# Where VectorE turns an expert's up and gate weights in a macaron block of two MoE passes and attention

## The diff under test

In VectorE's program the turns of up move from the end of an expert's first tile to a place right behind that tile's `mid`, and the turns of gate move behind the `mid` of its second tile (a third entry of `switch` is read for this). The running sums of the tile before are added ahead of the low parts of the middle (`middle_lo`), and in a first tile so are the low parts of down. ScalarE makes the high parts of down ahead of the middle's. The sync engine's order of loads follows the new order of turns.

```diff
                 link(nc.vector.scalar_tensor_tensor(same[:, 1:TILES], ...))
+                link(nc.vector.memset(same[:, 0:1], 0.0))
...
-            def by_switch(eng, t, body):
+            def by_switch(eng, t, body, third=False):
...
+                e_before = eng.value_load(self.switch[0:1, bass.ds(t.n - 1, 1)], min_val=0, max_val=OLD)
+
+                def not_down(e):
+                    when(eng, e_before < E, lambda: body(e, None, e_before), lambda: body(e, None))
...
 (sync engine)
-                def expert(e, e_next):
+                def expert(e, e_next, e_after):
                     if keeps:
-                        load_after(GATE, e, DOWN, e)
-                        load_after(UP, e, UP, e_next)
                         load_after(DOWN, e, GATE, e_next)
                         sp.dma_start(kept_rows(e), turned_gd[:]).then_inc(down_moved, 16)
+                        load_after(UP, e_next, UP, e_after)
+                        load_after(GATE, e_next, DOWN, e_next)
                     else:
-                        load_after(GATE, e, GATE, e_next)
-                        load_after(UP, e, UP, e_next)
                         sp.wait_ge(lo_done[GATE], e * PAIRS + PAIRS)
                         sp.dma_start(turned_gd[:], kept_rows(e)).then_inc(down_moved, 16)
+                        load_after(UP, e_next, UP, e_after)
+                        load_after(GATE, e_next, GATE, e_after)
...
 (ScalarE)
                         if e_down is None:
                             if e_next is not None:
                                 hi(GATE, e_next)
-                            middle(e_next)
+                                act.wait_ge(gu_done, t.n + 1)
+                                hi(UP, e_next)
+                            middle()
                         else:
-                            middle()
                             if not first:
                                 act.wait_ge(down_done, t.n)
                             hi(DOWN, e_down)
+                            middle()
...
 (VectorE; middle_lo is now m_lo and turn_x alone)
-                        if not first:
-                            accumulate(t.n - 1)
...
-                    def body(e_next, e_down):
-                        if not last:
-                            x_parts(At(t.n + 1, None, 1 - t.par))
-                        if e_down is None:
-                            if e_next is not None:
-                                lo(GATE, e_next)
-                            middle()
-                            if e_next is not None:
-                                lo(UP, e_next)
-                            middle_lo()
-                            if e_next is not None:
-                                turn(DOWN, e_next)
-                        else:
-                            middle()
-                            middle_lo()
-                            if first:
-                                turn(DOWN, 0)
-                            lo(DOWN, e_down)
-                            turn(GATE, e_down + 1)
-                            turn(UP, e_down + 1)
-                            if e_next is not None:
-
-                                lo(GATE, e_next)
-                                lo(UP, e_next)
-                                turn(DOWN, e_next)
+                    def body(e_next, e_down, e_before=None):
+                        if not last:
+                            x_parts(At(t.n + 1, None, 1 - t.par))
+                        if e_next is not None and e_down is None:
+                            if e_before is not None:
+                                turn(GATE, e_before + 1)
+                            lo(GATE, e_next)
+                            middle()
+                            lo(UP, e_next)
+                            accumulate(t.n - 1)
+                            middle_lo()
+                            turn(DOWN, e_next)
+                            return
+                        middle()
+                        if e_before is not None:
+                            turn(GATE, e_before + 1)
+                        if first:
+                            turn(DOWN, 0)
+                        if e_down is not None:
+                            turn(UP, e_down + 1)
+                        if not first:
+                            accumulate(t.n - 1)
+                        if e_down is not None:
+                            lo(DOWN, e_down)
+                        middle_lo()
+                        if e_next is not None:
+                            turn(GATE, e_down + 1)
+                            lo(GATE, e_next)
+                            lo(UP, e_next)
+                            turn(DOWN, e_next)
```

More of the change, by code:

```diff
@@ L670, in by_switch @@
                 e_next, e_down = switch_at(eng, t.n + 1), switch_at(eng, t.n)
+                if not third:
+                    when(eng, e_next < E,
+                         lambda: when(eng, e_down < E, lambda: body(e_next, e_down), lambda: body(e_next, None)),
+                         lambda: when(eng, e_down < E, lambda: body(None, e_down), lambda: body(None, None)))
+                    return
+                e_before = eng.value_load(self.switch[0:1, bass.ds(t.n - 1, 1)], min_val=0, max_val=OLD)
+                def not_down(e):
+                    when(eng, e_before < E, lambda: body(e, None, e_before), lambda: body(e, None))
                 when(eng, e_next < E,
-                     lambda: when(eng, e_down < E, lambda: body(e_next, e_down), lambda: body(e_next, None)),
-                     lambda: when(eng, e_down < E, lambda: body(None, e_down), lambda: body(None, None)))
+                     lambda: when(eng, e_down < E, lambda: body(e_next, e_down), lambda: not_down(e_next)),
+                     lambda: when(eng, e_down < E, lambda: body(None, e_down), lambda: not_down(None)))
             block = ctx.enter_context(nc.Block())
@@ L688, in kept_rows @@
                     return rows[e] if isinstance(e, int) else rows[bass.ds(e, 1)].rearrange("o p w -> (o p) w")
-                def expert(e, e_next):
+                def expert(e, e_next, e_after):
                     if keeps:
-                        load_after(GATE, e, DOWN, e)
-                        load_after(UP, e, UP, e_next)
                         load_after(DOWN, e, GATE, e_next)
                         sp.dma_start(kept_rows(e), turned_gd[:]).then_inc(down_moved, 16)
-                    else:
-                        load_after(GATE, e, GATE, e_next)
-                        load_after(UP, e, UP, e_next)
+                        load_after(UP, e_next, UP, e_after)
+                        load_after(GATE, e_next, DOWN, e_next)
+                    else:
                         sp.wait_ge(lo_done[GATE], e * PAIRS + PAIRS)
                         sp.dma_start(turned_gd[:], kept_rows(e)).then_inc(down_moved, 16)
-                with sp.Fori(0, E - 1) as j:
-                    expert(j, j + 1)
-                expert(E - 1, E - 1)
+                        load_after(UP, e_next, UP, e_after)
+                        load_after(GATE, e_next, GATE, e_after)
                 if keeps:
+                    load_after(GATE, 0, DOWN, 0)
+                    load_after(UP, 0, UP, 1)
+                else:
+                    load_after(GATE, 0, GATE, 1)
+                    load_after(UP, 0, UP, 1)
+                with sp.Fori(0, E - 2) as j:
+                    expert(j, j + 1, j + 2)
+                expert(E - 2, E - 1, E - 1)
+                if keeps:
+                    load_after(DOWN, E - 1, GATE, E - 1)
+                    sp.dma_start(kept_rows(E - 1), turned_gd[:]).then_inc(down_moved, 16)
                     sp.wait_ge(down_moved, E * 16)
+                else:
+                    sp.wait_ge(lo_done[GATE], E * PAIRS)
+                    sp.dma_start(turned_gd[:], kept_rows(E - 1)).then_inc(down_moved, 16)
+                sp.wait_ge(nat_in[GATE], E * 64 + 64)
             @block.gpsimd
@@ L851, in tile, with middle @@
                     first = isinstance(t.n, int) and t.n == 0
[L853 to L856, removed]
+                    def middle():
                         act.wait_ge(mt_done, t.n + 1)
@@ L980, in body @@
                             lo(DOWN, e_down)
+                        middle_lo()
+                        if e_next is not None:
                             turn(GATE, e_down + 1)
-                            turn(UP, e_down + 1)
-                            if e_next is not None:
-                                lo(GATE, e_next)
-                                lo(UP, e_next)
-                                turn(DOWN, e_next)
-                    by_switch(dve, t, body)
+                            lo(GATE, e_next)
+                            lo(UP, e_next)
+                            turn(DOWN, e_next)
@@ L991, in _ @@
+                    by_switch(dve, t, body, third=True)
                 used = used_count(dve)
```

## What the kernel has to compute

```python
def moe(x):                                   # 32 experts, 4 of them per token, 4096 tokens of 1024
    xs = x[tok_sorted]                        # rows sorted by expert
    g = ragged_dot(xs, gate_weight.T, group_sizes)     # 1024 -> 512
    u = ragged_dot(xs, up_weight.T, group_sizes)       # 1024 -> 512
    o = ragged_dot(silu(g) * u, down_weight.T, group_sizes)   # 512 -> 1024
    return zeros.at[tok_sorted].add(o * flat_weight[perm])
x = x + 0.5 * moe(layernorm(x))
x = x + attention(layernorm(x))
x = x + 0.5 * moe(layernorm(x))
```

## Where the time went without the edit

| | |
|---|---|
| time, median of 3 (us) | 7508.1 (7495.86 to 7508.26) |
| the profiled execution: its time, its span (us) | 7489.16, 7487.5 |
| busy share: PE, DVE, ACT, POOL | 92%, 57%, 31%, 25% |
| mean granted TensorE clock | 0.962 |
| first MoE pass | from about 205 to 2790 us of the span |
| second MoE pass | from about 5005 to 7480 us |

### Its profile

The page is one execution under the profiler, slowest core; times in us unless marked ns, Lnnn a source line. Parts: engine busy times, 40 slices in busy tenths (PEclk is TensorE's granted clock), DMA queues, the critical chain, the costliest instruction groups (busy, mean ns, idle before and its releaser), DMA issues. The chain is left out here.

```text
span 7487.5 us, 109772 instructions
## 1 busy us (share of the span) xinstructions
PE 6864.5 (92%) x32880; PEld 5469.7 (73%) x32881; DVE 4244.2 (57%) x5782; ACT 2323.5 (31%) x3591; POOL 1897.6 (25%) x2164
## 2 busy tenths in 40 slices
PE   4799999999999978999997999969999999999997
PEld 2577777777777766888876777757777777777776
DVE  8565565556566646666664433435555555555554
ACT  5222222222222214555553222222223222232221
POOL 0333333333333330000000000013434334333333
PEclk9899999999999988999998999989999999999999
DMA  8777777767878752111102232256566665656663
GB/s 293 177 191 177 183 191 178 181 170 191 190 179 195 183 139 81 46 48 45 50 35 109 106 112 101 104 135 167 164 166 168 161 163 165 168 165 172 166 179 114
DMA packets 608797, 1105.34 MB, mean 148 GB/s; under 512 B 45538, under 2 KB 447458, under 8 KB 596192
## 3 DMA queue, kind: packets, MB, share of 16 engines
q1 hardware_dynamic: 462432, 663.04, 36.6%
q0 software_dynamic: 127872, 408.00, 17.6%
q10 hardware_dynamic: 18432, 33.56, 1.2%
HBM read 825.51 MB, written 306.18 MB: 151 GB/s over the span
## 5 line engine op out<-in xcount | busy, mean ns | idle before, releaser
L718 POOL DMA_INDIRECT m_xg<-normalized_rows,m_x_at x1080 | 1137.9, 1054 | 474.5 <-issue 256.4
L77 PE MATMUL m_ps_g<-m_w_hi,m_x_hi 128*128 128x512 f32 x2112 | 899.7, 426 | 94.8 <-DVE m_x_lo L935 77.3
L858 ACT CAST m_m_hi<-m_ps_m 128x512 fp32r<-128x512 f32 x266 | 155.9, 586 | 2641.5 <-PE m_ps_m L809 2641.5
L78 PE MATMUL m_ps_g<-m_w_lo,m_x_hi 128*128 128x512 f32 x2112 | 871.8, 413 | 0.0
L79 PE MATMUL m_ps_g<-m_w_hi,m_x_lo 128*128 128x512 f32 x2112 | 868.6, 411 | 0.0
L77 PE MATMUL m_ps_o<-m_w_hi,m_m_hi 128*128 128x512 f32 x2112 | 841.4, 398 | 15.7 <-DVE m_w_lo L922 7.9
L79 PE MATMUL m_ps_o<-m_w_hi,m_m_lo 128*128 128x512 f32 x2112 | 840.3, 398 | 0.0
L78 PE MATMUL m_ps_o<-m_w_lo,m_m_hi 128*128 128x512 f32 x2112 | 840.0, 398 | 0.0
L79 PE MATMUL m_ps_u<-m_w_hi,m_x_lo 128*128 128x512 f32 x2112 | 838.5, 397 | 0.0
L77 PE MATMUL m_ps_u<-m_w_hi,m_x_hi 128*128 128x512 f32 x2112 | 838.1, 397 | 0.0
L78 PE MATMUL m_ps_u<-m_w_lo,m_x_hi 128*128 128x512 f32 x2112 | 837.8, 397 | 0.0
(11 more groups left out here) (258 smaller groups left out, 12438.0 us busy)
## 6 DMA issues: line engine op xcount, KB each, us to landing
m_nat_gate_down<-n_L_ffn_gate_weight_dram SPq DMA_DIRECT2D x264, 512.0 KB
m_nat_up<-in_L_ffn_up_weight_dram SPq DMA_DIRECT2D x264, 512.0 KB, 14.2
m_nat_gate_down<-n_L_ffn_down_weight_dram SPq DMA_DIRECT2D x128, 512.0 KB, 10.6
turned_down_weights<-m_turned_gate_down SPq DMA_DIRECT2D x32, 2048.0 KB, 18.3
m_turned_gate_down<-turned_down_weights SPq DMA_DIRECT2D x32, 2048.0 KB, 8.8
attention_weights<-s_prob_t ACTq DMA_DIRECT2D x128, 256.0 KB, 2.4
v_prob_t<-attention_weights SPq DMA_DIRECT2D x32, 1024.0 KB, 5.7
m_xg<-normalized_rows,m_x_at POOLq DMA_INDIRECT x1080, 4.0
```

The source lines that it names most:

```text
L77: nc.tensor.matmul(out, x_hi, w_hi, start=start, stop=False)
L78: nc.tensor.matmul(out, x_hi, w_lo, start=False, stop=False)
L718: nc.gpsimd.indirect_dma_start(xg[t.par][:, b * 256:(b + 1) * 256], None, self.xn.rearrange("n (a h) -> (n a) h", a=4), bass.IndirectOffse ...
L858: nc.scalar.copy(m_hi[:].rearrange("p k t -> p (k t)"), ps_m[:]).then_inc(mhi_done, 1)
```

## Timing with the edit

The kernel now needs 5.6% more time.

The kernel after the change takes 7928.8 us (7907.97 to 7930.5) against 7505.0 us before on the same chips: a ratio of 1.056, with an interval of 1.054 to 1.0581. It is 424 us slower, where 309 us less were forecast.

The account below looks back on a forecast made before the run. TensorE was taken to bound both expert passes, standing still only for VectorE's `mid`. Gains of 251 us and 93 us, 344 us at most, less 35 us for remaining waits, left 309 us: 7199 us, range 7150 to 7290.

Parts of the forecast that it names:

- 309 us less were forecast: Whole kernel: the forecast gain, 344 us at most less 35 us for remaining waits.
- The change removes no work: VectorE's program: the change only moves turns into idle time and behind the second tile's `mid`, 4.6 us for up's turns.
- the sum: Both passes: 251 us in the first and 93 us in the second, together 344 us at most.
- VectorE's block of low parts and turns: First tile of an expert: work before the next `mid`, to shrink by 9 us against a stall of about 6.
- 93 us were to be won, at most: Second pass: 65.8 us of waits for `mid`, scaled by 8.1 / 5.75, an estimate.
- the loss behind a wait: After a `mid` wait: TensorE's granted clock of 0.84 costs 2.1 us an expert, beside 6.0 us.
- 251 us were to be won: First pass: 31 changes of expert, each losing 8.1 us before the change.
- 35 us off the whole: Allowance for running sums waiting for their load and gate's turns waiting for the store of turned down weights.
- the old stall: First pass: TensorE's transposes of the middle waiting for VectorE's `mid`, 183.9 us.
- the strongest way to slower: Expert's first and last tile: late sums hold TensorE 2.8 us in 124 tiles, 347 us; slower by over 0.2%: chance 0.03.

## Afterwards

### Why the prediction was wrong

The main cause: VectorE's tile loop grew from 300 to 424 instructions in the first pass (272 to 382 in the second), and from then on its code was loaded again in every round. The instruction queue moved 815 packets instead of 32, and VectorE stood 1363.3 us at the head of its tiles, waiting for no data, instead of 67.3. Shown by two pairs of runs that differ only in instructions that are never run and a branch past them in each tile. The new order in a loop of 208 and 194 instructions (VectorE's branches for experts of one or two tiles left out, and the turns of gate of the second tile in a small branch of their own) took 7256.1 us, and filled up to 424 and 382 it took 7718.7 us; the old order took 7494.8 us, and filled up to 426 and 384 it took 7847.1 us. The four kernels moved 30, 813, 32 and 814 packets. While its loop is held, the new order is 238 us faster than the kernel before; the length of the loop turned that gain into a loss.

- "The change removes no work", and the sum had no term for what it adds. This is the step that failed. The work of VectorE's engine is indeed the same (4244.2 us busy before, 4235.2 after), but a third entry read from the table makes six copies of a tile's body out of four, for each of two buffer parities. That the page before shows only 32 packets of code for 7487.5 us, so that the loops were held whole, was there to be read and was not. What the runs put in place of the missing term: 463 us for the new order and 352 us for the old one, by instructions that never run.
- That TensorE bounds both passes and stands still for `mid` because of VectorE's block of low parts and turns ahead of it is borne out by the second pass. With the new order in the small loop, that pass has no wait of TensorE for another engine left: 2000.00 us busy of 2000 at a granted clock of 1.00, where before it was 1928.36 us at 0.99.
- Of the second pass 93 us were to be won, at most. With the small loop it was 129.2 us (2389.7 to 2260.5 us). The estimate took the loss behind a wait from the first pass; it was low, though it was called the most that could be won.
- Of the first pass 251 us were to be won, with 35 us off the whole for the load of the sums and the store of the turned weights. With the small loop 87.0 us were won (2516.8 to 2429.8 us), so the 35 us stood for far too little. Once the old stall is gone, the load of the running sums is what comes late: VectorE waits 616.6 us for it in the first pass, up to 15.2 us at once, against 70.2 us before, and TensorE waits 69.3 + 30.3 us for VectorE there.
- As the strongest way to slower, the sums ahead of the low parts of the middle were to hold them up in every expert's first and last tile, for 7546 us. This had the sign of the outcome but neither its size nor its cause: putting the sums back behind the low parts, in the small loop, gave 7253.4 instead of 7256.1 us, no difference. The late load costs the same from either place in that loop.
- The forecast of 7199 us for the whole would have missed the small loop's 7256.1 us by 57 us, which lies in the stated range of 7150 to 7290, partly by luck: the second pass won more than forecast and the first pass far less. The kernel as it was written missed it by 730 us. The 673 us between the two kernels belong to the larger loop with its branches; 463 us of them came back when the small loop was filled up by instructions that never run.

Where the loss lies in the profiled executions, which are 438 us apart: 103 to 105 us behind each pass, where the loop goes on for 14 rounds without a tile in use (a round takes 9.6 us instead of 1.0, only to branch past its own code), and about 121 us in each pass, as the balance of what the new order wins and what the loads take.

The Trainium skill, page "Runtime: NRT & Kernel Launch", section "Instruction fetch mechanics", states the mechanism (two blocks of 256 instructions, and a taken branch outside of them waits for a DMA fetch). The runs agree that branching through a long loop loads code, as in the empty rounds of 9.6 us with five packets each. Placing the loops by the block size that the Trainium skill states did not stop the loading: the large loops at a place picked to lie in two blocks took 7781.0 us and still moved 817 packets, and the old loop of 300 instructions at a place picked to touch three took 7496.3 us with 33 packets. The measurement decides: here 300 instructions, as counted in the built program, were held at both places tried, and loops of 382 and 424 at neither. How many instructions of the chip one of the built program becomes was not measured.

What stays open: why the kernel after the change is 210 us slower than the small loop filled up to the same length, with as many packets (815 and 813); and why another place of the same large loops took off 148 us with no packet less. In both, the idle time at the head of VectorE's tiles is less as well, 1126.2 and 1155.6 us against 1363.3, so both differences show in the length of these stalls. Which branches meet code that has to be loaded may decide it; no run took that apart. Where between 300 and 382 instructions, as the built program counts them, the limit lies, no run shows.

### What to carry to other kernels

Count the instructions of each engine's loop before adding a branch to it, and look at the packets of the instruction queue: in these runs 30 to 33 went with loops that are held, and 813 to 817 with a loop that is loaded again each round, which showed as idle time without a releaser behind a branch, up to 16.8 us at once. Such idle time alone is no sign: with the running sums put back in the small loop it came to 253.3 us with 30 packets, in 173 waits of about 2 us at most. A condition that chooses between whole copies of a tile's body multiplies code; a small conditional around the one part that differs gives the same order of work for a few instructions. Here that was worth 673 us, together with leaving out the branches for experts of one or two tiles, which these data never take; a kernel that must serve such experts has to keep them, and no run shows what the small conditional is worth with them kept. Rounds that do nothing are cheap only while the code stays in place.

### What the runs showed of the hardware

- Code that never runs is not free: 105 such instructions a tile (91 in the second pass) added 463 us to one kernel, and 60 (53) added 352 us to another; the packets went from 30 to 813 and from 32 to 814.
- The price of a round that only branches through a loop that is too long: 9.6 us (125.3 us for 13 rounds, five packets of 8 KB each), against 1.0 us where the loop is held.
- In the passes such a stall reached 13.5 us in the first and 16.8 us in the second, longer than a whole empty round, while weights and rows were being moved (the DMA engines' busy share was 0.75 in a stretch of 2000 us of the first pass). Whether the code's packets queue behind the weights' was not tested.
- TensorE's granted clock is lower where these stalls are. After the change TensorE was busy 10.37 of the 12 us from 1252 to 1264 us of the trace, and 6.31 of the next 9 us at a mean clock of 0.63, so part of that stretch ran at the lower level of 1.2 GHz; the stretches on both sides have 1.00 and 0.99. Over the whole kernel the mean was 0.940 after the change, 0.962 before and 0.973 with the small loop, and it was 1.00 in the stretch of the second pass where TensorE never waits.
